# A decoder layer on eight cores: last stage in channel chunks over two banks, token difference by a matmul, all engines' calls in a new order

## The chip, the cores and the metric

The kernel runs on the 8 cores of one Trainium2 chip, every core with two of the 16 sequences. The metric is the device time of the slowest core in microseconds. Engines are named as in the profile: PE (TensorE matmul), PEld (its weight loads), DVE (VectorE), ACT (ScalarE), POOL (GpSimd), SP (SyncE, which here only issues DMAs).

## What is computed

x has 16 sequences of 100 tokens by 256 channels, ctx 361 tokens by 256. Three blocks follow each other, each with a residual and a layer norm over the channels:

```python
x = _layernorm(x + _L0_attn_ref(x, ...))          # 8 heads, each row keeps its 10 largest scores, gated mix with a distilled copy
x = _layernorm(x + _L0_xattn_ref(x, ctx_1024, ...)) # 16 heads of 16 against the 361 context tokens
x = _layernorm(x + _L0_ffn_ref(x, ...))
# the last one:
x_prev = jnp.concatenate([jnp.zeros((B, 1, C), x.dtype), x[:, :-1, :]], axis=1)
xr = mu_r * x + (1.0 - mu_r) * x_prev
xk = mu_k * x + (1.0 - mu_k) * x_prev
r = jax.nn.sigmoid(jnp.einsum('btc,dc->btd', xr, W_r))
k = jnp.einsum('btc,dc->btd', xk, W_k)
out = r * jnp.einsum('btc,dc->btd', jnp.square(jax.nn.relu(k)), W_v)
```

All is float32.

## The kernel before

The two sequences of a core (b = 0 and 1) go through the same stages, interleaved. Every engine has its own list of calls, written out by hand; an engine works through its list in that order and waits at a call until the semaphores that it names have come. Nothing is moved at run time, so the lists decide who waits for whom. PSUM is eight banks of 512 floats, and a bank's next writer waits for the last reader of what was there.

The stages, with the names of the calls:

- Projections: `project_qk(k, c)` makes q (k=0) or k (k=1) of both sequences, channel chunk c of 128, from the transposed x (L636). Each of the four is two fp32 matmuls, and an fp32 matmul is two rows of the trace, so four rows. ACT adds q's bias (L376), DVE k's (L1236). `scores1` (L648) and `evac_s1` (L383) follow.
- First attention on DVE: for each half of four heads a round of `top8`, `neg_max`, `without_top8`, `next8` (L1106, L1112, L1116, L1122), then `keep` (L1130), which masks the exponentials that ACT made (`exps1`, L432). PE turns them (`turn_p1`, L719), multiplies (`values1`, L729); `inverse1`, `attended1` (L1136, L1141), `turn_a1`, `distil`, `mix1` (L1150), `out1` (L754), `residual1` (L1156) and the layer norm `stats`, `mean_var`, `guard`, the power on POOL (L324), `norm` (L1100). In between PE makes the keys and values of the context (`project_k2` L687, `project_v2` L703), and ACT evacuates the keys twice, rounded (`high_k2`, L410) and whole (`evac_k2`, L415). POOL subtracts them (`low_keys`, L306). SP then copies both into `kstack` by 12 DMAs per sequence (L246): eight when the rounded keys are there, and behind them four when the low ones are.
- Second attention: x is turned (`turn_norm`, `evac_x1T`), `project_q2` (L770), `high_q2`, `low_q2` (L1160), `select_q2` (L787, L788), spread on ACT (`spread_first`, L470) and DVE (`spread_second`, L1167). For each of 16 heads `scores_max` on PE (L806) needs all of that sequence's `kstack`, and `head_max` on DVE (L1174) takes its largest. After four heads `max_row` (L821) and `evac_mrow` (L474) put the maxima in place; then for 12 units `scores2` (L840), `exp2` (L485) and `values2` (L855). At the end `evac_oT` (L489), `turn_out` (L867), `inverse2`, `attended2` (L1180, L1185), `turn_a2`, `evac_aT2` (L495), `out2` (L880), `residual2` (L1192), layer norm.
- Last stage: `turn_norm(b, 1, ..)` (L761), `evac_x2T` (L501) behind a column of zeros, `shift` (L1197) takes the difference of neighbouring tokens, `shifted` makes xk and xr (L1204), `mix_k` (L888), `relu_k` (L506), `square` (L1209), `mix_r` (L897), `tanh_r` (L511), `mix_out` (L906), `receive` (L1215), `residual3` (L1220), layer norm, and the output DMA (L260).

`fill` calls put matmuls on zeros into places where PE would stand idle: 20 in six groups, beside 6 of `keep_busy` and 10 of `keep_warm_last`.

Of the kernel before, what the change touches and what calls it, by code (L numbers as in the profile page):

```python
# [16 lines left out]
ALU = mybir.AluOpType  # L17
# [43 lines left out]
def decoder_layer(nc, x, xT, ctxT, wpack, vecs, rows, wd, wg, wgp, eye, out):  # L61
    es = ExitStack()
    with es:
# [23 lines left out]
        OUT2 = 6  # L87
        MISC = (1, 3)
        RK = (MISC[0], 7)
        FF = (MISC[0], 2)  # L90

# [20 lines left out]
        def v(name):  # L112
# [63 lines left out]
        x2T = per_seq(sb, "x2T", [P, C, 1 + S])  # L176
        dx = per_seq(sb, "dx", [P, C, S])
# [14 lines left out]
        warm_ok, ones_ok, vx_ok, x2z_ok, stack_ok, minus_ok = (  # L192
            sem(n) for n in ("warm_ok", "ones_ok", "vx_ok", "x2z_ok", "stack_ok", "minus_ok"))
# [71 lines left out]
        def _(pool):  # L265
# [86 lines left out]
        def _(act):  # L352
# [134 lines left out]
            def evac_oT(b):  # L487
                act.wait_ge(pv2_ps[b], UNITS)
                act.activation(oT[b][:].rearrange("p c q -> p (c q)"), ps[:, OUT2, 0:NG * S], ACT.Copy  # L489
                               ).then_inc(oT_ok[b], 1)  # L490

            def evac_aT2(b):
                act.wait_ge(aT2_ps[b], 1)
                for c in range(C):
                    act.activation(aT2[b][:, c], ps[:, MISC[b], c * S:(c + 1) * S], ACT.Identity, bias=v(f"bv2_{c}")  # L495
                                   ).then_inc(aT2_ok[b], 1)

            def evac_x2T(b):
                act.wait_ge(x2T_ps[b], 1)
                act.wait_ge(x2z_ok, b + 1)  # L500
                act.activation(x2T[b][:, :, 1:1 + S], ps[:, MISC[b], 0:C * S].rearrange("p (c q) -> p c q", c=C), ACT.Copy  # L501
                               ).then_inc(x2T_ok[b], 1)

            def relu_k(b):
                act.wait_ge(kf_ps[b], 1)
                act.activation(kr[b][:].rearrange("p c q -> p (c q)"), ps[:, MISC[b], D:D + C * S], ACT.Relu  # L506
                               ).then_inc(kr_ok[b], 1)

            def tanh_r(b):
                act.wait_ge(r_ps[b], 1)  # L510
                act.activation(th[b][:], ps[0:S, RK[b], 0:D], ACT.Tanh, scale=0.5).then_inc(th_ok[b], 1)  # L511

# [5 lines left out]
            evac_s1(0, 1)  # L518
            exps1(0, 0, 2)
            exps1(0, 2, 4)  # L520
            half_gate_bias()
# [876 lines left out]
```

## Time and profile before

| | us |
|---|---|
| median of 3 runs | 86.17 (85.95 to 87.23) |
| the profiled run's own time | 86.11 |
| its slowest core, core 6, first to last instruction | 84.1 |
| the other cores' spans | 80.6 to 83.7 |

| engine (core 6) | busy us | share |
|---|---|---|
| PE | 71.9 | 86% |
| DVE | 53.0 | 63% |
| ACT | 41.7 | 50% |
| POOL | 21.0 | 25% |

A row of the timeline gives the start in us from the first instruction, the length, engine and line, operation, the tile written and the tiles read, and how many instructions were merged; a bracket tells how long the engine had stood idle and who released it. Rows of PE overlap, since matmuls are pipelined. The time of 86.11 is the span of core 6 and 2.0 us around it.

### The profile page before, as it was taken

To read this page: it belongs to the slowest core of one execution; us is meant where nothing else is said; L and a number is where in the kernel's file an instruction comes from. 1 tells how busy PE (TensorE), PEld (TensorE's weight loads), DVE (VectorE), ACT (ScalarE), POOL (GpSimd) and SP (SyncE) were. 2 spreads that over 40 slices of the span, in tenths; PEclk is the share of its full clock that TensorE was granted. 3 is DMA by queue.
4 is the path that set the end of the run, shared out by engine and by line. 5 is a ranking of instruction groups with operands and counts; after the bars stand their busy time and mean duration, and the time that the engine had idled before them with its cause. 6 is when DMAs were issued, how large, how long until landed. Compare 5 with 4: busy or idle time off the path is not lost.

```text
span 84.1 us, 1745 instructions; the slowest of 8 cores (80.6 to 84.1 us)
## 1 busy us (share of the span) xinstructions
PE 71.9 (86%) x607; PEld 52.9 (63%) x612; DVE 53.0 (63%) x193; ACT 41.7 (50%) x108; POOL 21.0 (25%) x40
## 2 busy tenths in 40 slices
PE   4927988799999999999999967999999999699800
PEld 1306953574787777886778756788888748347400
DVE  5602139999931599449999535989732572777560
ACT  0700328464955847883446889139798424111100
POOL 7999900311390024007006000000000200200230
PEclk9999579999999999999999999999999999999997
DMA  0989999971004665015625000000000000000002
GB/s 0 230 148 281 300 290 270 314 244 74 0 13 103 146 146 132 0 44 140 156 66 129 0 0 0 8 0 0 0 0 8 0 0 4 0 8 0 0 15 83
DMA packets 4608, 7.04 MB, mean 84 GB/s; under 512 B 808, under 2 KB 3120, under 8 KB 4472
## 3 DMA queue, kind: packets, MB, share of 16 engines
q1 hardware_dynamic: 3656, 5.53, 25.4%
q10 hardware_dynamic: 944, 1.41, 6.0%
q8 instruction: 5, 0.08, 0.4%
q14 instruction: 3, 0.02, 0.1%
HBM read 4.51 MB, written 0.20 MB: 56 GB/s over the span
## 4 chain that ended last, share of the span: by engine, by line
PE 51%; DVE 24%; DMA 7%; issue 7%; ACT 6%; POOL 1%; POOLq 1%; DVEq 0%
DMA w<-in_wpack 7%; PE ps L636 6%; PE ps L703 5%; PE ps L806 5%; PE ps L840 4%; PE ps L855 4%; DVE m L1174 4%; PE ps L687 3%; PE ps L888 3%; PE ps L729 3%; DVE rest L1130 3%; DVE top L1106 2%; PE ps L770 2%; PE ps L754 2%; PE ps L880 2%
## 5 line engine op out<-in xcount | busy, mean ns | idle before, releaser
L1174 DVE TENSOR_REDUCE m<-ps 100x1 fp32r<-100x361 f32 x32 | 15.2, 526 | 1.6 <-PE ps L806 1.5
L324 POOL TENSOR_TENSOR rstd<-var,mhalf 100x1 f32<-100x1 f32 x6 | 3.5, 580 | 42.9 <-DVE var L1096 42.9
L485 ACT ACTIVATE pe<-ps 121x400 f32<-121x400 f32 x24 | 10.8, 507 | 1.1 <-PE ps L840 0.9
L806 PE MATMUL ps<-kstack,qstack 128*100 128x362 f32 x32 | 9.9, 368 | 0.2 <-ACT qstack L470 0.2
L840 PE MATMUL ps<-qstack,kstack 128*121 128x200 f32 x48 | 8.3, 285 | 0.0
L840 PEld LDWEIGHTS ps<-qstack,kstack 128*121 128x121 f32 x48 | 6.8, 184 | 0.4 <-issue 0.2
L474 ACT ACTIVATE qstack<-ps 1x400 fp32r<-1x400 f32 x8 | 3.9, 492 | 6.1 <-PE ps L821 6.0
L703 PE MATMUL ps<-w,ctx 128*121 128x256 f32 (+1 forms) x24 | 6.7, 386 | 0.0
L636 PE MATMUL ps<-xT_sb,w 128*128 128x200 f32 x16 | 4.6, 466 | 2.0 <-DMA w<-in_wpack 2.0
L306 POOL TENSOR_TENSOR kl<-kt,kh 128x361 fp32r<-128x361 f32 x4 | 3.8, 954 | 8.8 <-ACT kt L415 8.7
L687 PE MATMUL ps<-ctx,w 128*128 128x361 f32 x16 | 6.0, 475 | 0.0
L636 PEld LDWEIGHTS ps<-xT_sb,w 128*128 128x128 f32 x16 | 3.8, 260 | 3.2 <-DMA xT_sb<-in_xT 2.8
L806 PEld LDWEIGHTS ps<-kstack,qstack 128*100 128x100 f32 x32 | 4.8, 166 | 1.4 <-DVE m L1174 0.5
L432 ACT ACTIVATE e<-s,negm 100x100 f32<-100x100 f32 x16 | 4.8, 369 | 1.5 <-DVE negm L1112 1.5
L855 PE MATMUL ps<-pe,vx 121*32 121x100 f32 x192 | 5.2, 251 | 0.4 <-DVE qstack L1167 0.4
L267 POOL MEMSET kstack<- 32x2888 f32 x2 | 4.9, 2502 | 0.3 <-POOLq L1390 0.3
L855 PEld LDWEIGHTS ps<-pe,vx 121*32 121x32 f32 x192 | 4.1, 109 | 1.3 <-ACT pe L485 0.6
L1167 DVE TENSOR_SCALAR qstack<-ps,vec 128x400 fp32r<-128x400 f32 x4 | 2.4, 630 | 3.7 <-PE ps L788 3.7
L618 PE MATMUL ps<-warm 128*128 128x512 bf16 x16 | 4.4, 380 | 0.2
L1130 DVE SCALAR_TENSOR_TENSOR rest<-s,top,e 100x100 f32<-100x100 f32 x16 | 4.6, 347 | 0.1
L612 PE MATMUL ps<-warm 128*128 128x512 bf16 x8 | 3.6, 626 | 1.2 <-DVE warm L1224 1.2
L703 PEld LDWEIGHTS ps<-w,ctx 128*121 128x121 f32 (+1 forms) x24 | 3.9, 184 | 0.7
(122 smaller groups left out, 142.4 us busy)
## 6 DMA issues: line engine op xcount, KB each, us to landing
kstack<-kh SPq DMA_DIRECT2D x16, 90.2 KB, 2.2
w<-in_wpack SPq DMA_DIRECT2D x5, 256.0 KB, 10.8
w<-in_wpack SPq DMA_DIRECT2D x1, 1024.0 KB, 14.4
ctx<-in_ctxT ACTq DMA_DIRECT2D x2, 361.0 KB, 11.5
kstack<-kl SPq DMA_DIRECT2D x8, 90.2 KB, 2.2
w<-in_wpack ACTq DMA_DIRECT2D x2, 256.0 KB, 9.9
xT_sb<-in_xT SPq DMA_DIRECT2D x1, 200.0 KB, 5.7
x_sb<-in_x SPq DMA_DIRECT2D x1, 200.0 KB
```

The lines of the kernel that those rows point to most:

```text
L267: pool.memset(kstack[b][TOP:P, :, 0:SC].bitcast(F32), 1.0).then_inc(stack_ok, 1)
L432: act.activation(e1[b][:, h], s1[b][:, h], ACT.Exp, bias=negm1[b][:, h:h + 1], scale=SCALE1).then_inc(e1_ok[b], 1)
L485: act.activation(pe2[:, (UNITS * b + u) % SLOTS], scores, ACT.Exp, scale=SCALE2).then_inc(exp_ok[b], 1)
L618: pe.matmul(ps[:, bank, :], warm[:, 0:P], warm[:], start=True, stop=True)
L636: last = pe.matmul(ps[:, QK1[n][c], 0:NB * S], W[n][:, i, c * P:(c + 1) * P], xT_sb[:, i].rearrange("p b s -> p (b s)"), start=(i == 0), s ...
L687: mm = pe.matmul(ps[:, K2[u], 0:SC], W["k2"][:, i, u * P:(u + 1) * P], ctx[:, b, i], start=(i == 0), stop=(i == C - 1))
L703: mm = pe.matmul(ps[0:n, V2[b][kc // 2], (kc % 2) * D:(kc % 2 + 1) * D], ctx[:, b, i, kc * KEYS:kc * KEYS + n], W["v2"][:, i], start=(i == ...
L806: pe.matmul(ps[0:S, MAX[(H2 * b + h) % len(MAX)], 0:SCR], qstack[b][:, g, t * S:(t + 1) * S], kstack[b][:, g, 0:SCR], start=True, stop=Tru ...
L840: last = pe.matmul(ps[0:KEYS, EXPS[u % NX], i * QW:(i + 1) * QW], kstack[b][:, 2 * g + i, kc * KEYS:(kc + 1) * KEYS], qstack[b][:, 2 * g + i],
L855: last = pe.matmul(ps[VW2 * j:VW2 * (j + 1), OUT2, g * S:(g + 1) * S], vx[b][:, kc, H4 * g + j], pe2[:, (UNITS * b + u) % SLOTS, j // 2, ( ...
L1130: dve.scalar_tensor_tensor(p1[b][:, h], s1[b][:, h], top2[b][:, h, TOPK - 9:TOPK - 8], e1[b][:, h], ALU.is_ge, ALU.mult).then_inc(p1_ok[b], 1)
L1174: dve.tensor_reduce(m2[b][:, h, 0:1], ps[0:S, MAX[(H2 * b + h) % len(MAX)], 0:SC], AX.X, ALU.max).then_inc(max_ok[b], 1)
```

## The change

The last stage and the end of the second attention are cut along the channels: chunk k of `inverse2`, `attended2`, `turn_out`, `turn_a2`, `evac_aT2`, `out2`, `relu_k`, `square` and `mix_out` is a call of its own, and the two chunks lie in two banks of PSUM (`TURN2`, `KF`). For sequence 1 `evac_oT` too comes in two halves. The token difference is no more a DVE subtraction on the turned x: POOL makes a 100x100 matrix `step` once (minus one on the diagonal, one beside it), and `turn_x2` multiplies it with the normed x right behind the two transposes, two fp32 matmuls of 128x100 per sequence. `shifted` reads that product from PSUM. The zero column and its memset go. The lists of all engines are in a new order from the projections on. The number of fillers stays: 20, 6 and 10.

```diff
-        OUT2 = 6
-        MISC = (1, 3)
-        RK = (MISC[0], 7)
-        FF = (MISC[0], 2)
+        OUT2 = ((6, 6), (6, 7))
+        TURN2 = ((1, 2), (6, 7))
+        Y2 = (1, 0)
+        XT2 = (1, 6)
+        STEP2 = (3, 7)
+        KF = ((2, 4), (4, 5))
+        R2 = (1, 3)
+        FF = (2, 0)
...
+            def one_step():
+
+                pool.tensor_scalar(step[:, 0:1], ident[0:S, 0:1], -1.0, None, ALU.mult).then_inc(step_ok, 1)
+                pool.tensor_tensor(step[:, 1:S], ident[0:S, 0:S - 1], ident[0:S, 1:S], ALU.subtract).then_inc(step_ok, 1)
...
+            def evac_oT(b, k):
+
+                act.wait_ge(pv2_ps[b], UNITS if b == 0 else UNITS // C * (k + 1))
+                g = slice(0, NG) if b == 0 else slice(k * NG // C, (k + 1) * NG // C)
+                act.activation(oT[b][:, g].rearrange("p c q -> p (c q)"),
+                               ps[:, OUT2[b][k], g.start * S:g.stop * S], ACT.Copy).then_inc(oT_ok[b], 1)
...
-            def relu_k(b):
-                act.wait_ge(kf_ps[b], 1)
-                act.activation(kr[b][:].rearrange("p c q -> p (c q)"), ps[:, MISC[b], D:D + C * S], ACT.Relu
-                               ).then_inc(kr_ok[b], 1)
+            def relu_k(b, c):
+                act.wait_ge(kf_ps[b], c + 1)
+                act.activation(kr[b][:, c], ps[:, KF[b][c], 0:S], ACT.Relu).then_inc(kr_ok[b], 1)
...
+            def turn_out(b, k):
+                pe.wait_ge(oT_ok[b], k + 1 if b > 0 else 1)
                 if b == 0:
                     pe.wait_ge(max_ok[NB - 1], H2)
-                else:
-                    pe.wait_ge(exp_ok[b], UNITS)
-                for g in range(NG):
-                    last = pe.transpose(ps[0:S, MISC[b], g * P:(g + 1) * P], oT[b][:, g], ident[:])
+                for g in range(k * NG // C, (k + 1) * NG // C):
+                    last = pe.transpose(ps[0:S, TURN2[b][k], (g % C) * P:(g % C + 1) * P], oT[b][:, g], ident[:])
...
+            def turn_x2(b):
+
+                pe.wait_ge(ln[1][b], 6)
+                pe.wait_ge(step_ok, 2)
...
+                    last = pe.transpose(ps[:, XT2[b], c * S:(c + 1) * S], xn[1][b][:, c * P:(c + 1) * P], ident[0:S, 0:S])
+                last.then_inc(x2T_ps[b], 1)
+                if b == 0:
+                    pe.wait_ge(exp_ok[NB - 1], UNITS - 2)
                 for c in range(C):
...
+                    last = pe.matmul(ps[:, STEP2[b], c * S:(c + 1) * S], xn[1][b][:, c * P:(c + 1) * P], step[:],
+                                     start=True, stop=True)
+                last.then_inc(x2T_ps[b], 1)
...
+            def mix_k(b, c):
+                if b == 0 and c == 1:
+                    pe.wait_ge(exp_ok[NB - 1], UNITS - 1)
+                for i in range(C):
+                    pe.wait_ge(shift_ok[b], i + 1)
+                    last = pe.matmul(ps[:, KF[b][c], 0:S], W["k"][:, i, c * P:(c + 1) * P], xk[b][:, i], start=(i == 0),
+                                     stop=(i == C - 1))
...
+            def mix_out(b, i):
+                if b == 0 and i == 0:
+                    pe.wait_ge(kr_ok[b], 1)
+                pe.wait_ge(ka_ok[b], i + 1)
+                mm = pe.matmul(ps[0:S, FF[b], 0:D], ka[b][:, i], W["v"][:, i], start=(i == 0), stop=(i == C - 1))
+                if i == C - 1:
+                    mm.then_inc(f_ps[b], 1)
...
             warm_up()
             project_qk(0, 0)
-            project_qk(0, 1)
             project_qk(1, 0)
             project_qk(1, 1)
+            project_qk(0, 1)
             scores1(0, 0)
...
-            def shift(b):
+                dve.tensor_tensor(y[1][b][:], ps[0:S, Y2[b], 0:D], xres[b][:], ALU.add).then_inc(ln[1][b], 1)
+
+            def shifted(b, dst, k):
                 dve.wait_ge(x2T_ok[b], 1)
-                dve.tensor_tensor(dx[b][:], x2T[b][:, :, 0:S], x2T[b][:, :, 1:1 + S], ALU.subtract
-                                  ).then_inc(shift_ok[b], 1)
-
-            def shifted(b, dst, k):
-                dve.wait_ge(shift_ok[b], 1)
+                dve.wait_ge(x2T_ps[b], 2)
                 dve.wait_ge(before_ok, 1)
                 for c in range(C):
-                    dve.scalar_tensor_tensor(dst[b][:, c], dx[b][:, c], before[:, k + c:k + c + 1], x2T[b][:, c, 1:1 + S],
-                                             ALU.mult, ALU.add).then_inc(shift_ok[b], 1)
-
-            def square(b):
-                dve.wait_ge(kr_ok[b], 1)
-                dve.tensor_tensor(ka[b][:], kr[b][:], kr[b][:], ALU.mult).then_inc(ka_ok[b], 1)
+                    dve.scalar_tensor_tensor(dst[b][:, c], ps[:, STEP2[b], c * S:(c + 1) * S],
+                                             before[:, k + c:k + c + 1], x2T[b][:, c], ALU.mult, ALU.add
+                                             ).then_inc(shift_ok[b], 1)
...
+            def square(b, c):
+                dve.wait_ge(kr_ok[b], c + 1)
+                dve.tensor_tensor(ka[b][:, c], kr[b][:, c], kr[b][:, c], ALU.mult).then_inc(ka_ok[b], 1)
```

PE, at the projections (`q1_in`, `k1_in`: the weights of q and k have landed). Before:

```order
L636 MATMUL ps<-xT_sb,w 128x200 [waits q1_in,xT_in]
L636 MATMUL ps<-xT_sb,w 128x200 x3
L636 MATMUL ps<-xT_sb,w 128x200 [waits k1_in,xT_in]
L636 MATMUL ps<-xT_sb,w 128x200 x3
L648 MATMUL ps<-k,q 100x100 [waits k1_ok,q1_ok]
```

And in the changed kernel, at the same place of PE:

```order
L650 MATMUL ps<-xT_sb,w 128x200 [waits q1_in,xT_in]
L650 MATMUL ps<-xT_sb,w 128x200
L650 MATMUL ps<-xT_sb,w 128x200 [waits k1_in,xT_in]
L650 MATMUL ps<-xT_sb,w 128x200 x5
L662 MATMUL ps<-k,q 100x100 [waits k1_ok,q1_ok]
```

The second projection of q moved from ahead of the two of k to behind them: six matmuls, not four, now stand behind the landing of k's weights.

ACT, where the second attention begins (`kh` rounded keys, `kt` whole keys, `qstack` of 128 partitions the spread queries, of 1 partition a row of maxima, `pe` exponentials). Before:

```order
L410 ACTIVATE kh<-ps,vec 128x361
L470 ACTIVATE qstack<-ps,vec 128x2x2x100 x2
L415 ACTIVATE kt<-ps,vec 128x361
L443 ACTIVATE aT<-ps,vec 128x100 x2
L451 ACTIVATE aTc<-aT,gbd 128x100 x2
L474 ACTIVATE qstack<-ps 1x400 x2
L485 ACTIVATE pe<-ps 121x400 x3
L456 ACTIVATE x1T<-ps 128x200
L485 ACTIVATE pe<-ps 121x400
L474 ACTIVATE qstack<-ps 1x400
L463 ACTIVATE qh<-ps,bq 128x100 x2
```

Now:

```order
L431 ACTIVATE vx<-ps 121x32x16
L435 ACTIVATE vx<-ps 119x16x16
L420 ACTIVATE kh<-ps,vec 128x361
L480 ACTIVATE qstack<-ps,vec 128x2x2x100 x2
L425 ACTIVATE kt<-ps,vec 128x361
L466 ACTIVATE x1T<-ps 128x200
L484 ACTIVATE qstack<-ps 1x400
L473 ACTIVATE qh<-ps,bq 128x100 x2
L495 ACTIVATE pe<-ps 121x400 x2
L484 ACTIVATE qstack<-ps 1x400
```

Sequence 1's first attention (`aT`, `aTc`) has left this place for an earlier one, and its x1T and qh stand ahead of the first exponential. The last evacuation of context values (`vx`) and the last rounded keys (`kh`) stand right ahead of the first spread.

DVE, from the layer norm of sequence 1's first attention to the head maxima. Now:

```order
L1124 BN_STATS st_1<-y_1 100x6 [waits ln0_1]
L1128 BN_AGGR mv_1<-st_1 100x2 [waits ln0_1]
L1132 TENSOR_SCALAR var_1<-mv_1 100x1 [waits ln0_1]
L1136 TENSOR_SCALAR xn_1<-y_1,mv_1,rstd_1 100x256 [waits ln0_1]
L1203 TENSOR_SCALAR qstack<-ps,vec 128x2x2x100 [waits select_ps0]
L1203 TENSOR_SCALAR qstack<-ps,vec 128x2x2x100
L1210 TENSOR_REDUCE m<-ps 100x1 [waits m2_ok,max_ps0]
L1210 TENSOR_REDUCE m<-ps 100x1 [waits max_ps0] x9
```

Before, the rows of L1088 to L1100 for sequence 1 stood between the head maxima of sequence 0; now no head maximum comes ahead of them.

## Rows read from the trace of the kernel before

**Rows 1.** The page: busy time and share of the span by engine.

```profile
PE 71.9 (86%) x607; PEld 52.9 (63%) x612; DVE 53.0 (63%) x193; ACT 41.7 (50%) x108; POOL 21.0 (25%) x40
```

**Rows 2.** Busy time by stretch, core 6; PE's granted clock is third from the end.

```profile
7.00:8.00 1.00, 1.00 (x7) 1.00 (x7) 0.06 (x1) 0.00 (x0) 1.00 (x4) 1.00 0.97 299
8.00:9.00 1.00, 1.00 (x5) 0.68 (x4) 0.00 (x0) 0.54 (x2) 0.97 (x1) 0.51 1.03 286
```

**Rows 3.** Timeline, core 6: k's weight DMA, its time to landing, weight loads.

```profile
1.19 0.42 SPq L229 DMA_DIRECT2D w<-in_wpack  x1
...
DMA to landing us min/median/max: 7.1/7.1/7.1
...
6.74 1.31 PEld L636 LDWEIGHTS ps<-xT_sb,w 128*128 128x128 f32 x8 [2.84 <-DMA xT_sb<-in_xT]
8.37 2.50 PEld L636 LDWEIGHTS ps<-xT_sb,w 128*128 128x128 f32 x8 [0.32 <-issue]
```

**Rows 4.** The same projections on core 4 and on core 2.

```profile
8.26 1.31 PEld L636 LDWEIGHTS ps<-xT_sb,w 128*128 128x128 f32 x8 [0.39 <-issue]
...
6.56 4.34 PE L636 MATMUL ps<-xT_sb,w 128*128 128x200 f32 x16 [1.75 <-DMA w<-in_wpack]
```

**Rows 5.** Timeline, core 6, DVE in the first attention.

```profile
12.40 0.76 DVE L1106 MAX8 top<-s 100x8 f32<-100x100 f32 x4 [0.53 <-ACT s L383]
15.11 1.22 DVE L1130 SCALAR_TENSOR_TENSOR rest<-s,top,e 100x100 f32<-100x100 f32 x4
...
27.02 0.55 DVE L1150 SCALAR_TENSOR_TENSOR mixT<-ps,gate,aTc 128x100 f32<-128x100 f32 x2 [2.04 <-PE ps L746]
```

**Rows 6.** The chain that ended last: start, us, what; a key chunk, a value chunk, project_q2.

```profile
24.78 0.61 PE ps L687 x2
...
25.56 0.45 PE ps L703 x2
...
46.39 1.06 PE ps L770 x8
```

**Rows 7.** Timeline, core 6, DVE in the second attention.

```profile
36.81 1.18 DVE L1167 TENSOR_SCALAR qstack<-ps,vec 128x400 fp32r<-128x400 f32 x2 [1.40 <-PE ps L788]
...
59.19 1.43 DVE L1174 TENSOR_REDUCE m<-ps 100x1 fp32r<-100x361 f32 x3 [0.18 <-PE ps L806]
```

**Rows 8.** Timeline, core 6, ACT: first and last of the exponentials.

```profile
43.79 0.50 ACT L485 ACTIVATE pe<-ps 121x400 f32<-121x400 f32 x1
...
64.82 0.90 ACT L485 ACTIVATE pe<-ps 121x400 f32<-121x400 f32 x2 [0.28 <-PE ps L840]
```

**Rows 9.** Key copies of sequence 1, core 6: issues, and time to landing.

```profile
36.03 4.42 SPq L246 DMA_DIRECT2D kstack<-kh  x7
41.13 3.61 SPq L246 DMA_DIRECT2D kstack<-kl  x4
...
kstack<-kl SPq DMA_DIRECT2D x8, 90.2 KB, 2.2
```

**Rows 10.** Timeline, core 6, from the end of the second attention.

```profile
66.92 0.50 ACT L489 ACTIVATE oT<-ps 128x400 f32<-128x400 f32 x1 [1.19 <-PE ps L855]
69.35 0.58 ACT L495 ACTIVATE aT<-ps,vec 128x100 f32<-128x100 f32 x2 [1.54 <-PE ps L873]
71.43 0.42 DVE L1192 TENSOR_TENSOR y<-ps,xres 100x256 f32<-100x256 f32 x1 [1.62 <-PE ps L880]
73.43 0.41 DVE L1100 TENSOR_SCALAR xn<-y,mv,rstd 100x256 f32<-100x256 f32 x1 [0.44 <-POOL rstd L324]
74.73 0.37 DVE L1197 TENSOR_TENSOR dx<-x2T 128x200 f32<-128x200 f32 x1
...
75.75 1.14 PE L888 MATMUL ps<-xk,w 128*128 128x100 f32 x8
...
77.71 1.11 PE L906 MATMUL ps<-w,ka 128*100 128x256 f32 x4
81.36 0.41 DVE L1100 TENSOR_SCALAR xn<-y,mv,rstd 100x256 f32<-100x256 f32 x1 [0.44 <-POOL rstd L324]
```

More of the change, by code:

```diff
@@ new lines, in _ @@
+            project_v2(0, 0, 1)
+            project_v1(1, 1)
+            project_v2(0, 1, 0)
+            turn_a1(0)
+            project_k2(0, 1, 1)
+            project_v2(0, 1, 1)
+            turn_p1(1, 0)
+            distil(0)
+            project_k2(1, 0, 0)
+            turn_p1(1, 1)
+            project_k2(1, 0, 1)
+            out1(0)
+            values1(1, 0)
+            values1(1, 1)
+            project_v2(1, 0, 1)
+            project_k2(1, 1, 0)
+            turn_a1(1)
+            project_v2(1, 1, 0)
@@ L959, in _ @@
+            project_v2(1, 1, 1)
+            project_v2(0, 2, 0)
+            turn_norm(0, 0, MISC1[0], 256, x1T_ps)
+            distil(1)
+            project_v2(0, 2, 1)
+            project_q2(0)
+            out1(1)
+            project_v2(1, 2, 0)
+            project_v2(1, 2, 1)
+            project_k2(1, 1, 1)
             select_q2(0, 0)
             select_q2(0, 1)
-            values1(1, 1)
+            fill(MISC1[1], 4, ln[0][1], 1)
             scores_max(0, 0)
@@ L1009, in _ @@
             values2(0, 3)
+            values2(0, 4)
             scores_max(1, 3)
+            scores2(0, 9)
             scores_max(1, 4)
+            scores2(0, 10)
+            scores2(0, 11)
             scores_max(1, 5)
-            values2(0, 4)
+            scores_max(1, 6)
+            max_row(1, 0)
+            scores_max(1, 7)
             values2(0, 5)
@@ L1016, in _ @@
             values2(0, 7)
-            values2(0, 8)
-            scores_max(1, 6)
-            max_row(1, 0)
-            scores_max(1, 7)
-            scores2(0, 11)
             scores_max(1, 8)
+            scores2(1, 0)
             scores_max(1, 9)
-            scores2(1, 0)
             scores_max(1, 10)
@@ L1027, in _ @@
             max_row(1, 1)
-            scores2(1, 2)
             scores_max(1, 11)
-            scores_max(1, 12)
+            values2(0, 8)
             values2(0, 9)
@@ L1057, in _ @@
             values2(1, 5)
+            turn_a2(0, 0)
+            turn_a2(0, 1)
+            scores2(1, 9)
+            scores2(1, 10)
+            scores2(1, 11)
+            turn_out(1, 0)
+            out2(0, 0)
+            out2(0, 1)
             values2(1, 6)
@@ L1261, in _ @@
             guard(0, 0)
-            without_top8(1, 1)
+            inverse1(1)
+            attended1(1)
             norm(0, 0)
-            next8(1, 1)
-            keep(1, 4, 8)
+            mix1(1)
             low_q2(0, 0)
+            residual1(1)
             low_q2(0, 1)
+            stats(1, 0)
+            mean_var(1, 0)
+            guard(1, 0)
+            norm(1, 0)
             spread_second(0)
-            inverse1(1)
             head_max(0, 0)
-            attended1(1)
             head_max(0, 1)
@@ L1280, in _ @@
             head_max(0, 8)
-            residual1(1)
-            stats(1, 0)
-            mean_var(1, 0)
-            guard(1, 0)
             head_max(0, 9)
+            low_q2(1, 0)
+            low_q2(1, 1)
             head_max(0, 10)
-            norm(1, 0)
             head_max(0, 11)
@@ L1318, in _ @@
             norm(0, 1)
-            shift(0)
-            inverse2(1)
-            attended2(1)
+            inverse2(1, 1)
+            attended2(1, 1)
             shifted(0, xk, C)
```

330 lines of the change are left out of this document (150 added, 180 removed).

## The prediction

> **What bounds the kernel now.** I began with the page: PE is busy for 86% of the 84.1 us span, DVE for 63% [rows 1]. That share is an average over stages with different limits, so next came the timeline, stage by stage. Three stretches are to be seen. In the first, up to about 28 us, the path goes through the weights' landing, the projections and then DVE: a round of `top8` to `next8` on four heads runs from 12.40 to 15.11, and its four `keep` masks take 1.22 us [rows 5]; four rounds of 2.7 and sixteen masks of 0.3 are 15.5 us in all. In the second, 28 to 67 us, PE, DVE and ACT are within a few us of each other. Head maxima begin behind the spread at 36.81 + 1.18 = 38.0 and run to 59.19 + 1.43 = 60.6 at 0.477 us each [rows 7], which is 15.3 us of work in 22.6; exponentials run from 43.79 to 65.72 at 0.47 each [rows 8], 24 of them in 21.9. Neither engine is full; each waits for the next in the lists. In the third, from oT of sequence 1 at 66.92 to the last norm's end at 81.77, it is one dependent chain: evacuate, turn, multiply, norm, turn, difference, mix, square, mix, norm [rows 10]. After it come 2.3 us of output DMA inside the span.
>
> I work on core 6, the slowest, and against its own run: 86.11 us, 2.0 above its span. The median of the runs is 86.17, so 0.06 is added at the end.
>
> **The change, part 1: the projections.** On core 6 k's weights are issued at 1.19 and land 7.1 us later, at 8.3. The weight loads of the two q projections take 1.31 us from 6.74, then PE stands for 0.32 and goes on at 8.37 [rows 3]; core 4 does the same, with 0.39 of waiting [rows 4]. So on late cores the landing of k's weights sets the time, and q's second projection fits ahead of it for nothing. The change puts it behind. Its price is one projection: 1.31/2 = **+0.65 us** at full clock. `scores1` needs it, and DVE's chain hangs on `scores1`, so it goes on the path. What hid it before was the landing. Where q's first projection alone lasts until the landing it costs nothing: core 2 took 4.34 us for the sixteen rows without a break [rows 4], in which q needed longer than the landing.
>
> Core 6 also shows another thing: the granted clock is 1.00 from 7 to 8 us and 0.51 from 8 to 9 [rows 2], that is 2.4 and then 1.2 GHz, after PE had waited 2.84 us for x [rows 3]. The last eight weight loads then took 2.50 us instead of 1.31. At that level the moved projection costs not 0.65 but 1.25 us. I take 0.65, since core 4 at the same place kept 1.31, and hold 1.25 as the upper bound; zero is the lower.
>
> **Part 2: DVE's first attention.** All of sequence 1's masks now come ahead of `mix1(0)`. DVE is then busy without a gap from 12.40 for 10.8 + 4.4 + 0.6 (`inverse1`, `attended1`) and reaches `mix1(0)` at about 28.0, not at 27.02 [rows 5]. In exchange sequence 1's second half is not left for after `norm(0,0)`.
>
> **Part 3: from `mix1` to the head maxima.** PE goes through its new list without a break from 26.6: four key chunks at 0.61, seven value chunks at 0.45 and `project_q2` at 1.06 [rows 6], which with both `out1` (0.86 each, two value chunks), `turn_p1`, `values1`, `distil` and the turns is 11.6 us, to the last key chunk at 38.2. `select_q2(0,0)` waits for sequence 1's context values, whose last evacuation comes at 38.15. ACT then makes the last rounded keys and spreads, until 40.0; DVE, after sequence 1's norm, spreads from 39.6 to 40.8. So the first head maximum is at 40.85 instead of 38.0 [rows 7]: 2.8 us later. But behind it DVE has less left. Before, 22.6 us held 15.3 of maxima and 4.5 of other work (`attended1` 0.6, `mix1` 0.55, residual and norm 1.6, `low_q2` 0.55, spread 1.2) and 2.8 of waits. Now 15.3 + 0.55 + 1.2 = 17.05 stand there. I lay the three lists side by side from 40 us on with the durations of the rows. DVE waits for PE in three places: about 0.9 after the first maximum of sequence 1, 0.6 for the maxima's banks behind `values2(0,8)` to `(0,11)`, 0.7 in small pieces. Its last maximum ends at 40.85 + 17.05 + 2.2 = 60.1, against 60.6.
>
> Within this lies a new near-collision. Rounded keys of sequence 1 are ready at 38.9 rather than at about 36.0. Their eight DMAs and the four of the low keys are issued from 36.03 to 44.74 before [rows 9], 8.7 us, and the last lands 2.2 later. Now that gives 38.95 + 8.7 + 2.2 = 49.8. `scores_max(1,0)` could go at 48.9, so PE stands 0.9 us, with `max_row(0,3)` and four `scores2` behind it; ACT waits for those. It is in the walk.
>
> ACT's exponentials begin at 45.2 (behind `max_row(0,0)`, its evacuation and qh of sequence 1) against 43.79, and have 17.3 us of work to the end of the last one: 24 at 0.47, seven rows of maxima at 0.49, a spread, oT one and a half times, aT. The walk finds 2.5 us of waits and ends at 65.0; before it was 65.72 [rows 8], with 4.6 of waits. PE, with `turn_out(1,0)` and `out2(0)` among the last values, ends its last `values2` at 65.7; before it was 66.8, just ahead of oT at 66.92 [rows 10]. So **-1.05 us**. This is the weakest term: 23 us of PE work stand behind 39.95, so 62.9 is the floor, and if DVE and ACT wait as much as before it is 67.0.
>
> **Part 4: the last stage.** E is the end of the last `values2` (66.8 before). Four fillers (0.85) now stand ahead of `turn_out(1,1)`, so its first result comes at E+1.25, as before (1.3). Residual and norm of sequence 0 begin later, at E-1.1, since `out2(0)` is later; its norm ends at E+1.6 and `attended2(1,1)`, behind it on DVE, at E+2.1. `out2(1,1)` also waits behind `turn_x2(0)` and an evacuation; y of sequence 1 is ready at E+3.95, but DVE is in `shifted(0)` until E+4.2, so `residual2(1)` ends at E+4.65, against 71.85 - 66.8 = 5.05. That saves 0.4. The difference: two transposes, then two fp32 matmuls, no such row before, by the nearest (four of 128x100 in 1.14 [rows 10]) 0.5 for two; the evacuation runs beside them. Before, `shift` cost 0.37 and its wait [rows 10]. That saves 0.2, and PE is ready for `turn_x2(1)` only at E+6.85, 0.1 to 0.2 late. Reading the product from PSUM costs `shifted` 0.55 for two, as the like of it in `mix1` [rows 5]. Cut in chunks, the first relu starts after half of `mix_k`. A chunk of 128x100 costs ACT 0.29 (aT, 0.58 for two [rows 10]), so two chunks cost it 0.58, and the first is done when the second half of `mix_k` ends. The squares (0.23 each, DVE) end at E+10.2, and of `mix_out(1)` (1.11 with its end, [rows 10]) only the second half comes after them. f is ready at E+10.95; before 78.82 - 66.8 = 12.0. `guard(0,2)` behind `receive(1)` takes 0.15 back. The last norm ends at E+14.0 against 81.77 - 66.8 = 15.0: **-1.0 us**, bounds 0.3 (all waits of DVE doubled) to 1.5 (none).
>
> Sum: 0.65 - 1.05 - 1.0 = -1.4; 86.11 - 1.4 = 84.7, and with 0.06 for the median **84.8 us**.
>
> The TensorE clock in the Trainium skill: TensorE: Matmul & The Clock Gate, Part 1, says that the throttled clock is the default, activity releases it and idling brings it back. By that rule the longer stand of PE between the first projection and k's landing speaks against the change: the drop that core 6 shows would come again or come on more cores, and the sum would be 84.8 + 0.6 = 85.4. By core 4's row it stays 84.8.
>
> **Rivals.**
> 1. *The middle packs better.* The keys' DMAs are issued in less time, or spread earlier, and land by 48.7; PE's stand of 0.9 is gone, and the slowest core is one like core 2, for which the projection costs nothing: 84.8 - 0.9 - 0.65 = 83.2, and 82.6 with a last stage at its bound. For it: 17 us of DVE and ACT work in 25 us leave room. Against it: the lists wait in order. Chance 0.27.
> 2. *Slower: keys of sequence 1 land late.* Place: `scores_max(1,0)`. Price: one us for each by which the landing passes 49.8, for PE's list is in order and all of sequence 1's maxima stand behind it. With 1.2 us more until the rounded keys are ready (ACT behind context values) and 0.8 more of issue, 84.8 + 2.0 = 86.8, slower than before. It decides from a landing at 51.2 on. Against it: seven of the twelve are on their way while PE is busy. Chance 0.12.
> 3. *The clock.* As above, 1.2 GHz through all projections on the slowest core: 85.4. For it: core 6 shows it before. Chance 0.15 (part of "within 2%").
> 4. *The last stage gives its gain back*, since DVE serves both sequences in one list, and the middle gains nothing: 86.11 + 0.65 - 0.3 = 86.4. Chance 0.10.
>
> The forecast itself has 0.36, with its own range 84.0 to 85.6.
>
> **How the numbers follow.** A change of 2% (1.7 us) is about what a measurement of this kernel can tell from none. Faster by more than that is below 84.45: all of rival 1 (0.27) and some two fifths of the forecast's own range (0.15), 0.42. Slower, over 87.9: the far end of rival 2 and a mishap in rival 4, 0.06. Within: 0.52. The range 82.9 to 86.8 leaves out the better third of rival 1 and the worse half of rivals 2 and 4.
>
> **What would show it.** Part 1: on late cores the weight loads of L650 split four and twelve, not eight and eight, and `scores1` starts 0.65 later. Part 3: first head maximum near 41 us, exponentials from 45, last maximum near 60; a wait of PE before the first L820 of sequence 1, released by a DMA. Part 4: 14.0 to 14.2 us from the last `values2` to the last norm's end. The prediction fails if the waits of ACT between its first and last exponential differ from 2.5 us by more than 1.5, or if the start of the slowest core moves.

## The result and the profile after

The changed kernel takes **83.16 us** (median of 4 runs, 82.98 to 83.33) against 86.30 of the kernel before beside it: ratio 0.965, 95% interval 0.962 to 0.969. The forecast was 84.8, so the sign was right and the gain, 3.1 us, about twice the 1.4 of its sum. In some executions one die runs slower at a lower granted clock, or the time is over 1.5% above the fastest of the same kernel; ratios leave these executions out, medians and lists of times do not. The profiled run took 82.98; its slowest core is core 4, with a span of 80.9. Of the page, busy time by engine and the chain by engine:

```profile
PE 71.0 (88%) x620; PEld 53.6 (66%) x620; DVE 53.4 (66%) x197; ACT 43.3 (54%) x111; POOL 21.6 (27%) x40
...
PE 59%; DVE 11%; DMA 11%; SPq 10%; issue 3%; ACT 2%; POOL 1%; POOLq 1%
```

Busy time has hardly moved (PE 71.9 to 71.0, DVE 53.0 to 53.4 [rows 1]): what went is waiting. Three points cut the span: the first `scores1` row (s), the end of the last `values2` (E), and the last norm's end.

| us | start to s | s to E | E to last norm's end | rest | span |
|---|---|---|---|---|---|
| before, core 6 | 11.34 | 55.50 | 14.93 | 2.3 | 84.1 |
| forecast | 12.0 | 54.4 | 14.0 | 2.3 | 82.7 |
| after, core 4 | 11.55 | 53.69 | 13.33 | 2.3 | 80.9 |

The last stage takes 13.33 or 13.34 on each of the eight cores (14.93 before); s to E takes 52.99 to 53.85 on them (55.27 to 56.00 before), and s lies anywhere from 8.05 to 11.55, by when a core's data land and at which pace it runs its projections.

**Projections.** The rows that answer to [rows 2, 3], core 4: timeline, then busy time by stretch (PE's granted clock third from the end).

```profile
5.83 0.64 PEld L650 LDWEIGHTS ps<-xT_sb,w 128*128 128x128 f32 x4 [1.92 <-DMA xT_sb<-in_xT]
7.64 3.67 PEld L650 LDWEIGHTS ps<-xT_sb,w 128*128 128x128 f32 x12 [1.18 <-issue]
```

```profile
7.00:8.00 1.00, 0.33 (x1) 0.36 (x2) 0.00 (x0) 0.28 (x1) 1.00 (x3) 0.86 0.96 321
8.00:9.00 1.00, 1.00 (x4) 1.00 (x4) 0.00 (x0) 0.15 (x1) 0.95 (x2) 0.50 1.07 278
```

The loads split four and twelve, PE stands for 1.18, and behind the stand the clock is at 0.50 (1.2 GHz) from 7.7 to 11.2. From the loads' resumption to s are 3.9 us; core 6 before, also at 0.50, had 8.37 to 11.34, 3.0. So the order costs 0.9 there, where the prediction's upper bound was 1.25, and an earlier landing (loads resumed at 7.64, not 8.37) hides 0.7 of it.

**The middle.** DVE, core 4, answering to [rows 5, 7]:

```profile
12.59 0.76 DVE L1142 MAX8 top<-s 100x8 f32<-100x100 f32 x4 [1.50 <-ACT s L393]
...
25.61 1.94 DVE L1166 SCALAR_TENSOR_TENSOR rest<-s,top,e 100x100 f32<-100x100 f32 x8
27.77 0.55 DVE L1186 SCALAR_TENSOR_TENSOR mixT<-ps,gate,aTc 128x100 f32<-128x100 f32 x2 [0.22 <-PE ps L760]
...
39.55 1.18 DVE L1203 TENSOR_SCALAR qstack<-ps,vec 128x400 fp32r<-128x400 f32 x2
40.74 3.79 DVE L1210 TENSOR_REDUCE m<-ps 100x1 fp32r<-100x361 f32 x8
...
46.10 2.94 DVE L1210 TENSOR_REDUCE m<-ps 100x1 fp32r<-100x361 f32 x6
48.95 1.17 DVE L1203 TENSOR_SCALAR qstack<-ps,vec 128x400 fp32r<-128x400 f32 x2
...
52.32 2.35 DVE L1210 TENSOR_REDUCE m<-ps 100x1 fp32r<-100x361 f32 x5 [0.88 <-PE ps L820]
...
57.54 1.93 DVE L1210 TENSOR_REDUCE m<-ps 100x1 fp32r<-100x361 f32 x4 [0.82 <-PE ps L820]
```

The first head maximum is at 40.74 (38.0 before) and the last ends at 59.47 (60.62): the stretch of maxima takes 18.7 us instead of 22.6, where the prediction laid 19.25. ACT's exponentials, answering to [rows 8], then the key copies of sequence 1 and the wait for them, answering to [rows 9]:

```profile
45.11 1.01 ACT L495 ACTIVATE pe<-ps 121x400 f32<-121x400 f32 x2
...
52.52 0.90 ACT L495 ACTIVATE pe<-ps 121x400 f32<-121x400 f32 x2 [0.56 <-PE ps L854]
53.66 0.49 ACT L484 ACTIVATE qstack<-ps 1x400 fp32r<-1x400 f32 x1 [0.25 <-PE ps L835]
...
62.77 1.30 ACT L495 ACTIVATE pe<-ps 121x400 f32<-121x400 f32 x3
```

```profile
39.06 5.07 SPq L251 DMA_DIRECT2D kstack<-kh  x8
44.17 3.46 SPq L251 DMA_DIRECT2D kstack<-kl  x4
```

```profile
49.29 0.57 PE L820 MATMUL ps<-kstack,qstack 128*100 128x362 f32 x2 [0.40 <-DMA kstack<-kl]
```

PE waits for the low keys, landed at 49.3; 49.8 was forecast.

**The last stage**, core 4, E = 65.24 (the end of the last `values2`), answering to [rows 10]:

```profile
65.30 0.34 ACT L501 ACTIVATE oT<-ps 128x200 f32<-128x200 f32 x1 [1.23 <-PE ps L871]
...
66.13 0.41 DVE L1136 TENSOR_SCALAR xn<-y,mv,rstd 100x256 f32<-100x256 f32 x1 [0.66 <-POOL rstd L333]
...
67.36 0.61 PE L909 MATMUL ps<-step,xn 100*128 100x100 f32 x4
...
68.07 0.55 DVE L1239 SCALAR_TENSOR_TENSOR xk<-ps,before,x2T 128x100 f32<-128x100 f32 x2 [1.07 <-PE ps L909]
...
68.99 0.41 DVE L1232 TENSOR_TENSOR y<-ps,xres 100x256 f32<-100x256 f32 x1
...
70.93 0.41 DVE L1136 TENSOR_SCALAR xn<-y,mv,rstd 100x256 f32<-100x256 f32 x1 [0.21 <-POOL rstd L333]
...
71.66 0.61 PE L909 MATMUL ps<-step,xn 100*128 100x100 f32 x4
...
72.36 0.55 DVE L1239 SCALAR_TENSOR_TENSOR xk<-ps,before,x2T 128x100 f32<-128x100 f32 x2 [1.02 <-PE ps L909]
72.74 1.14 PE L918 MATMUL ps<-xk,w 128*128 128x100 f32 x8
...
73.47 0.25 ACT L516 ACTIVATE kr<-ps 128x100 f32<-128x100 f32 x1 [1.27 <-PE ps L918]
...
74.27 0.26 DVE L1245 TENSOR_TENSOR ka<-kr 128x100 f32<-128x100 f32 x1
...
74.58 1.03 PE L932 MATMUL ps<-w,ka 128*100 128x256 f32 x4
...
75.98 0.15 DVE L1132 TENSOR_SCALAR var<-mv 100x1 f32<-100x1 f32 x1
...
78.16 0.41 DVE L1136 TENSOR_SCALAR xn<-y,mv,rstd 100x256 f32<-100x256 f32 x1 [0.44 <-POOL rstd L333]
```

`residual2(1)` (y at 68.99) ends at E+4.16; E+5.0 before, E+4.65 forecast. The product f of sequence 1 ends at 75.61, E+10.37; 12.0 before, 10.95 forecast. The first relu (0.25, forecast 0.29) starts before `mix_k` has ended. `guard(0,2)` (0.15 at 75.98) overlaps the end of `receive(1)`, `residual3(1)` follows at 76.10, and from f to the last norm's end are 2.96 us as before (2.95), so it costs nothing.

### The profile page after: what moved, and what is told of

It is laid out like the page before. It is cut to its first block, busy times and chain, and to the rows that moved or that the text cites. A ratio compares the mean times of both kernels' runs of the same rounds, so it can differ in the third digit from the quotient of the medians.

```text
span 80.9 us, 1774 instructions; the slowest of 8 cores (77.4 to 80.9 us)
## 1 busy us (share of the span) xinstructions
PE 71.0 (88%) x620; PEld 53.6 (66%) x620; DVE 53.4 (66%) x197; ACT 43.3 (54%) x111; POOL 21.6 (27%) x40
## 3 DMA queue, kind: packets, MB, share of 16 engines
q10 hardware_dynamic: 944, 1.41, 6.1%
## 4 chain that ended last, share of the span: by engine, by line
PE 59%; DVE 11%; DMA 11%; SPq 10%; issue 3%; ACT 2%; POOL 1%; POOLq 1%
SPq L251 9%; DMA w<-in_wpack 8%; PE ps L717 6%; PE ps L871 6%; PE ps L650 5%; PE ps L854 5%; PE ps L701 5%; PE ps L820 4%; PE ps L743 3%; DVE rest L1166 3%; DMA kstack<-kl 3%; DVE top L1142 3%; PE ps L918 2%; DVE rest L1152 2%; PE ps L895 2%
## 5 line engine op out<-in xcount | busy, mean ns | idle before, releaser
L854 PE MATMUL ps<-qstack,kstack 128*121 128x200 f32 x48 | 7.8, 274 | 0.0
L650 PEld LDWEIGHTS ps<-xT_sb,w 128*128 128x128 f32 x16 | 4.3, 284 | 3.1 <-DMA xT_sb<-in_xT 1.9
L632 PE MATMUL ps<-warm 128*128 128x512 bf16 x20 | 5.4, 382 | 0.0
L386 ACT ACTIVATE q<-ps,vec 128x200 f32<-128x200 f32 x2 | 0.9, 427 | 7.0 <-DMA vec<-in_vecs 3.5
L626 PE MATMUL ps<-warm 128*128 128x512 bf16 x8 | 3.4, 608 | 1.2 <-DVE warm L1260 1.2
```

What stands on the lines that cost most here:

```text
L632: pe.matmul(ps[:, bank, :], warm[:, 0:P], warm[:], start=True, stop=True)
L650: last = pe.matmul(ps[:, QK1[n][c], 0:NB * S], W[n][:, i, c * P:(c + 1) * P], xT_sb[:, i].rearrange("p b s -> p (b s)"), start=(i == 0), s ...
L854: last = pe.matmul(ps[0:KEYS, EXPS[u % NX], i * QW:(i + 1) * QW], kstack[b][:, 2 * g + i, kc * KEYS:(kc + 1) * KEYS], qstack[b][:, 2 * g + i],
```

## The experiments

The theory going in: the gain is that of two independent parts, the middle's lists (about 2 us) and the last stage (1.6), less a projection on late cores. Code and rows left out are marked by `...`; a `#` in a cut is a remark, not code.

**1. Taking the change apart.** The whole change without the new place of the projection, measured twice:

```
             project_qk(0, 0)
+            project_qk(0, 1)
             project_qk(1, 0)
             project_qk(1, 1)
-            project_qk(0, 1)
```

> The changed kernel with one thing undone: both projections of q come ahead of the two of k again. Theory (k's landing sets the time of late cores): q's second projection fits ahead of the landing for nothing, so scores1 starts earlier on late cores by one projection, 0.5 to 0.6 us at full clock, and the time falls from 83.16 to about 82.6 us. In the weight loads of the projections the split is eight and eight. Rival (the order costs nothing, since the slowest core is one whose first projection alone lasts until the landing): 83.1 to 83.3 us.

> The changed kernel with the projections in the old order once more, in five rounds, since its first measurement had few undisturbed executions. Theory: the projection's 0.6 us come back where k's weights land late: 83.2 - 0.6 = 82.6, ratio to the kernel before 0.958. Rival (the start of the slowest core is set by something else): 83.2, ratio 0.965.

Measured: ratio 0.955 (0.942 to 0.969), then a median of 82.33 and 0.945 (0.935 to 0.955). Each ratio rests on two executions: 82.06 and 82.36 of four, and 80.63 and 81.59 of six, of which three more took 82.3 to 83.2. The changed kernel was repeated for comparison:

> The changed kernel itself once more, as the base line for the two measurements of it with the projections in the old order (ratios 0.955 and 0.945 to the kernel before). Theory: 83.2 us and a ratio of 0.965, so the moved projection costs the changed kernel 0.6 to 1.2 us. Rival (it costs nothing that can be measured, as in the kernel before, where it gave 1.002): a ratio of 0.955 or below here too.

It gave a median of 82.84 against 85.83 of before beside it, 0.965, without an interval. The direction is the theory's; how much the projection's old place is worth in the changed kernel is open between 0.5 us (the medians) and 1.7 (0.945 against 0.965 of 86). The same move alone in the kernel before:

> The kernel before with only the four projections in the new order (q of sequence 1 last). Theory: the moved projection lies behind k's weights on late cores, so the stretch from their landing to the first scores1 grows by 0.6 us (2.3 at full clock instead of 1.7), and nothing later takes it back: about +0.6 us, ratio 1.007. Rival (it is hidden, because the waits of the old lists between the masks and the head maxima take it up): ratio 1.000, with a stretch from the first scores1 to the last values2 shorter than 55.3.

Ratio 1.002 (0.998 to 1.006): +0.2 us, at most 0.5. That is the rival's figure, but not its mechanism: s to E is not shorter (55.5 to 56.0). At full pace the theory's stretch is there: core 0 resumes at 6.89 and has s at 9.12, 2.2 us, against 8.26 to 9.90, 1.6, on core 4 before. But the slowest core is not one at full pace. The same timeline's weight loads in e12, cores 0 and 2:

```profile
6.13 0.64 PEld L650 LDWEIGHTS ps<-xT_sb,w 128*128 128x128 f32 x4 [2.23 <-DMA xT_sb<-in_xT]
```

```profile
5.31 1.17 PEld L650 LDWEIGHTS ps<-xT_sb,w 128*128 128x128 f32 x4 [1.41 <-DMA xT_sb<-in_xT]
7.57 3.38 PEld L650 LDWEIGHTS ps<-xT_sb,w 128*128 128x128 f32 x12 [1.09 <-issue]
```

Core 2 takes 0.29 per load, core 0 0.16, though the granted clock reads 1.00 on both. Most cores begin at the slow pace and soon leave it. Where it holds for most of the sixteen loads, in this way or by a fall of the granted clock as on core 4 after, call the core half-paced. On half-paced cores s lies at 10.4 or later, on all others at 9.9 or earlier, and each of the fourteen profiles has one to four of them. With q first their sixteen loads last 4.1 to 5.2 us (2.7 at full pace), and PE stands between q and k on only one of 21 of them (core 6 before), so there is little to hide. With k early it stands on 13 of 16, for 0.4 to 1.5 us. Yet the latest s of a profile is 10.5 to 12.2 with q first (nine profiles, mean 11.2) and 11.2 to 11.6 with k early (five, mean 11.4). The difference of 0.2 is that of e9, but it is within the spread of the nine, so these runs do not show it apart from nothing.

The new last stage on the old lists (e2, the cut below against the kernel before), and the new lists with the old last stage (e3, which keeps the lines with a minus):

```
+            shifted(1, xk, C)
...
+            relu_k(1, 0)
+            relu_k(1, 1)
...
-            shift(1)
...
-            relu_k(1)
```

> One part alone: the last stage and its lists as changed (from scores2(1,6) of PE, exp2(1,7) of ACT and inverse2(0,0) of DVE on), and all lists ahead of them in the order of before. Theory (the parts add up): the stretch from the last values2 to the last norm's end is 13.3 to 13.5 us as in the changed kernel (14.9 before), the stretch ahead of it as before, and the time is 86.3 - 1.6 = 84.7 us. Rival (the last stage gains only because sequence 0 arrives in a better place by the new lists): the stretch stays over 14.3 us and the time at 85.5 us or more.

> The other part alone: the new order of all engines up to the last stage, with the old last stage and its old order. Theory (the parts add up): from the start of scores1 to the last values2 1.5 to 1.8 us less than before, the last stage at 14.9 us, and the time 86.3 - 1.6 = 84.7 us. Rival (new lists and the new last stage need each other): not below 85.7 us.

e2: ratio 0.977 (0.959 to 0.995); E to the end 13.33 or 13.34 on all cores, s to E 55.5 to 56.2 on seven. e3: 0.989 (0.981 to 0.998); 14.92 or 14.93, and s to E 53.1 to 54.8, mean 54.0. The last stage is independent of the middle to 0.01 us; its 1.6 us are 1.9% of 86, within e2's interval. The middle is not quite independent:

```
             project_qk(0, 0)    # e10: e3 with the projections in the old order
+            project_qk(0, 1)
             project_qk(1, 0)
             project_qk(1, 1)
-            project_qk(0, 1)
```

> Projections in the old order and the old last stage (14.93 us), with only the lists from scores1 to the last values2 in the new order. Theory: the middle alone is worth 1.8 to 2.0 us, so the stretch from the first scores1 to the last values2 is 53.5 (55.5 before) and the time 86.2 - 2.0 = 84.2, ratio 0.977. Rival (the gain seen so far in the middle hangs on the order of the projections, by which sequence 1's scores come early or late): the stretch stays at 54.5 or above, ratio 0.987.

s to E is 53.5 to 54.3, mean 53.9, and the last stage 14.93; the four runs took 83.0, 84.6, 84.7 and 89.9, too few for a ratio. The mean is nearer the theory's 53.5 than the rival's 54.5, but 0.4 short of it, and e3 has the same 54.0, so the projections' order is not what matters. The place is visible: from the last head maximum to E are 6.1 us in e3 and e10, 5.77 after. There the new last stage splits oT of sequence 1 and takes its first half ahead of the last exponentials, but which of its calls gives the 0.4 was not isolated. On the old lists the same calls gain nothing there: the stretch is 6.47 in e2 and 6.22 before. So of the middle's 2.0 (mean 55.5 to 53.5) 1.6 are its own lists, and 0.4 appear only with both parts together.

**2. The token difference.** With the matmul taken out and the old subtraction in its place, in an otherwise new kernel:

```
+            def shift(b):
...
+                dve.tensor_tensor(dx[b][:], x2T[b][:, :, 0:S], x2T[b][:, :, 1:1 + S], ALU.subtract)
...
             attended2(1, 1)
+            shift(0)
             shifted(0, xk, C)
```

> The changed kernel with the token difference as before: DVE subtracts the shifted x (128x200, 0.37 us and its wait, behind the evacuation) and the two fp32 matmuls per sequence are gone. Theory (the matmul saves what I summed): for sequence 1 the path from the transposes to xk is 0.2 us longer and PE is 0.5 us freer per sequence; the time rises by 0.1 to 0.3 us, to 83.3 to 83.5 us. Rival (the PE time of the matmuls is worth as much as the DVE time): no change, 83.1 to 83.2 us. Second rival (the difference by matmul is where the last stage's gain over my sum comes from): 83.8 us or more.

Ratio 0.976 (0.966 to 0.987), median 84.02, last stage 13.98 or 13.99 on every core: +0.65, more than the theory's 0.1 to 0.3. It is the second rival that holds, by its time (83.8 or more) and by its place. The DVE rows, core 4, E = 65.36:

```profile
68.06 0.37 DVE L1226 TENSOR_TENSOR dx<-x2T 128x200 f32<-128x200 f32 x1 [0.94 <-ACT x2T L508]
...
69.40 0.42 DVE L1222 TENSOR_TENSOR y<-ps,xres 100x256 f32<-100x256 f32 x1
...
71.47 0.41 DVE L1126 TENSOR_SCALAR xn<-y,mv,rstd 100x256 f32<-100x256 f32 x1 [0.44 <-POOL rstd L330]
...
73.13 0.56 DVE L1233 SCALAR_TENSOR_TENSOR xk<-dx,before,x2T 128x100 f32<-128x100 f32 x2
```

y of sequence 1 ends at E+4.46 instead of 4.16, its norm at E+6.52 instead of 6.10, and from there to xk are 1.25 us instead of 1.02. So 0.42 arise before sequence 1's difference comes at all: the subtraction of sequence 0 stands ahead of `residual2(1)` in DVE's list. A kernel with the subtraction for sequence 0 alone, and with q first as in e1, tests that:

```
+                    dve.wait_ge(shift_ok[b], 1)      # b == 0 only
...
+            shift(0)
```

> The kernel of e1 with the token difference on DVE for sequence 0 alone; sequence 1 keeps the matmul. e4 with both on DVE made the last stage 13.98 us instead of 13.33, where I had summed 0.2. Theory (sequence 0's difference lies on sequence 1's path too, since residual2(1) stands behind shifted(0) in DVE's list): this alone costs 0.4 us, 13.70 to 13.80 us, and the other 0.23 of e4 are sequence 1's own. Rival (the whole 0.65 is sequence 1's own, through its evacuation and the wait for it): 13.33 to 13.40 us.

Last stage 13.84, +0.51, against 0.65 for both. The row of y for sequence 1, core 4, E = 62.34:

```profile
66.51 0.42 DVE L1235 TENSOR_TENSOR y<-ps,xres 100x256 f32<-100x256 f32 x1
```

It ends at E+4.59, 0.13 later than in e4, so a part of the 0.51 is this kernel's own (the forecast was 13.70 to 13.80). Either way sequence 0's difference is the larger price, 0.4 to 0.5 of the 0.65, and sequence 1's 0.1 to 0.2.

**3. Chunks.** relu and square in one piece each, with both chunks of the product in one bank (from e1):

```
-            relu_k(1, 0)
-            relu_k(1, 1)
+            relu_k(1)
```

> The kernel of e1 with relu and square of the last stage each in one call of 128x200 per sequence again, behind the whole of mix_k, the product in one bank; everything else in chunks as changed. Theory (chunks let the first relu run beside the second half of mix_k and the first half of mix_out beside the second square): the last stage is 0.2 to 0.3 us longer than e1's 13.33, 13.55 to 13.65 us. Rival (two small calls cost what the overlap gives): 13.3 to 13.4 us.

The last stage takes 13.59, +0.26. Core 4's rows for sequence 1 show what the chunks avoid:

```profile
70.73 0.34 ACT L516 ACTIVATE kr<-ps 128x200 f32<-128x200 f32 x1 [1.72 <-PE ps L917]
71.10 0.37 DVE L1244 TENSOR_TENSOR ka<-kr 128x200 f32<-128x200 f32 x1 [0.59 <-ACT kr L516]
71.52 0.68 PEld L931 LDWEIGHTS ps<-w,ka 128*100 128x100 f32 x4 [0.39 <-DVE ka L1244]
```

In one piece 0.34 and 0.37 are dependent in full; in chunks only one of 0.25 and one of 0.26 stand behind the last of `mix_k`. That is 0.2 of the 0.26; whether one bank instead of two has a part in the rest was not tested.

**4. The keys of sequence 1.** Half of the high keys issued by ACT instead of SP, so that they land earlier:

```
+            def stack_high(j0, j1):
+                    act.dma_start(kstack[1][...], kh[1][PAIR * j:PAIR * (j + 1)])
...
             evac_k2(1, 1)
+            stack_high(0, 2)
             evac_x1T(1)
+            stack_high(2, 4)
```

> The kernel of e1 (changed kernel, both q projections first) with four of sequence 1's twelve key copies issued by ACT instead of SP, in two pairs beside evac_x1T(1), where ACT stands idle for over 2 us. Theory (SP's row of issues, 9.4 us behind the rounded keys, makes scores_max(1,0) wait 0.4 to 0.6 us for a DMA): the copies land about 2.5 us earlier, the wait is gone, scores1 to the last values2 falls from 53.3 to 52.8 us, and the time is 0.4 to 0.5 us under e1's 82.2. Rival (DVE's spread and its list bound that place, so PE's stand costs nothing): the stretch stays at 53.3 us. Second rival (four issues of 0.5 us on ACT push its first exponentials back): the stretch is longer, 53.6 us or more.

Ratio 0.956 (0.944 to 0.968), no better than e1, from which it starts. Timeline, core 4, PE and then DVE:

```profile
49.01 0.49 PE L831 MATMUL ps<-kstack,qstack 128*100 128x362 f32 x2
...
52.14 2.37 DVE L1221 TENSOR_REDUCE m<-ps 100x1 fp32r<-100x361 f32 x5 [0.42 <-PE ps L831]
```

PE's wait for the DMA is gone, and DVE's for PE halves (0.88 to 0.42). The head maxima now take 18.27 to 18.30 us on all cores; in the changed kernel 18.28 to 18.86. So the keys' landing costs nothing to 0.6 there. Yet s to E is 52.8 to 54.4, mean 53.6, against 53.3 in e1, and not the theory's 52.8: with the keys out of the way the stretch before the first maximum is longer (28.7 to 30.3, mean 29.6, against 28.7 to 29.9, mean 29.1, in e1). That is where the second rival put it, and its 53.6 is met by the mean; but the cores of one kernel differ by more than this, and whether ACT's four issues lengthen the stretch was not isolated.

**5. The fillers.** All twenty dummy matmuls out of e1's kernel (`keep_busy` and `keep_warm_last` stay):

```
-            fill(MISC1[0], 3, v1_ok, 1)
-            fill(MISC1[1], 4, ln[0][1], 1)
-            fill(MAX[2], 3, v2_ok[1], 1)
-            fill(MROW, 3, second_ok[0], 2)
-            fill(MROW, 3, mrow_ok[1], 3)
-            fill(MAX[2], 4, max_ok[1], H2)
```

> The kernel of e1 without the 20 fillers (six calls of fill) between the projections and the last stage; keep_busy and keep_warm_last stay. Theory (they stand in places where PE would wait anyway and the granted clock does not need them): the granted clock stays at 1.00 from 20 us on, scores1 to the last values2 within 0.2 us of 53.3, the last stage 13.1 to 13.3 us. Rival (they hold the clock up): in the places without them the granted clock falls to 0.5 in stretches and the time rises by 1 us or more.

Two of six runs, 82.25 and 82.70, are within 0.4 us of e1's 82.06 and 82.36 (ratio 0.965, 0.952 to 0.977), four take 85.8 to 87.3. In the profile, one of these four, six cores have s to E of 53.0 to 54.7, cores 2 and 6 58.1. Busy time by stretch, core 6 (PE's granted clock third from the end):

```profile
20.00:30.00 10.00, 9.69 (x35) 7.56 (x36) 6.75 (x40) 4.40 (x14) 0.95 (x1) 0.53 0.01 2
30.00:40.00 10.00, 10.00 (x67) 8.32 (x67) 3.91 (x11) 5.86 (x15) 3.17 (x4) 0.96 0.50 112
```

On both the clock stays at its lower level for some 10 us (20.5 to 30.8 on core 6), and s to E is about 4 us longer. Fillers cost next to nothing where PE waits anyway (the last stage is 13.32 without, 13.33 with), and they are worth their place, though they don't hold the clock for certain: core 6 of e2 has 0.50 from 15.8 to 19.2 us and s to E of 58.1, core 6 of e11 0.50 from 18.8 to 22.3 and 56.6.

## Why the prediction was right, and where it was not

The sign and the range of 82.9 to 86.8 held, the latter near its lower end. The time was 1.6 us too high: 83.16 lies outside the 84.0 to 85.6 that the text gives its own forecast, and in "faster by more than 2%", to which it gave 0.42 against 0.52 for "within". All three terms were mis-sized, to the same side.

- *Projections, +0.65.* The step that failed is the choice of core: "I take 0.65, since core 4 at the same place kept 1.31". Core 4 ran at full pace, where the price is 0.6 (e9), but the slowest core is a half-paced one, where rows show 0 (the sixteen loads go through, as on core 2 of [rows 4]) to 0.9 (the profiled core 4). s of the profiled run came only 0.2 later. That it was so little there is luck, since k's weights landed 0.7 earlier on that core; over all profiles the latest s differs by 0.2, within its spread.
- *The middle, -1.05*, of which the text said that it was the weakest. Measured -1.8. The first head maximum at s+29.5 was 29.2 (0.3). The stretch of maxima at 19.25 was 18.73: the waits were right (2.2 forecast, 2.1 in the rows), but neighbouring rows of DVE overlap at their ends (46.10 + 2.94 = 49.04, the next starts at 48.95), so the work was 16.6 and not 17.05. ACT's waits between its first and last exponential were 2.1 (0.17, 0.56, 0.25, 0.38, 0.29, 0.29 and 0.18) against 2.5. PE's stand for the keys, 0.9, was 0.4. From the last maximum to E are 5.77 instead of the 5.6 laid, 0.2 the other way. A slip of the working had no effect: 12.40 + 10.8 + 4.4 + 0.6 is 28.2 and not 28.0, while `mix1(0)` began at 27.77.
- *The last stage, -1.0.* Measured -1.6, past its bound of 1.5. The step that failed is the difference's 0.2. It was costed where it appears in sequence 1's chain, and e4 shows 0.65, of which e4's rows and e8 give 0.4 to 0.5 to sequence 0's, since DVE serves both in one list. `residual2(1)` ended at E+4.16 and not 4.65; with the subtraction in e4 it ends at 4.46, so 0.3 of this is the difference's. The other 0.2 stand with the norm of sequence 0, laid at E+1.6 and ended at E+1.3. `guard(0,2)` (0.15) cost nothing.
- *Rivals.* The first, 83.2, hits the time, but by luck: it takes 0.9 from the keys and 0.65 from the projection and leaves the last stage at -1.0. PE's stand for the keys gave 0.5, the projection 0.45, and 0.6 came from the last stage; the slowest core was not one like core 2 either. The second (landing at 51.2 or later) didn't come: 49.3. The third came in its condition and not in its time: the slowest core did run most of its projections at 1.2 GHz, but so it did before. The Trainium skill, TensorE: Matmul & The Clock Gate, Part 1, says that idling brings the throttled clock back; the traces agree in that each of the seven falls among the projections stands behind a stand of PE of 0.3 to 1.5 us (below). The fourth did not come: the last stage gave 1.6 and not 0.3.

## What to carry to other kernels

In a last stage that two items share, cost an operation once for every item whose path it stands on in the engine's list, and not only where it is used. Moving work off a shared in-order engine (here DVE) to one that stands idle there (PE) can pay more than what it saves in its own chain (0.65 against 0.2 here). The time is that of the latest core: price a move at the kernel's start on the cores that are late in the trace, and at their pace, not on the one whose rows are cleanest.

## What the runs showed of the hardware that was not expected

- Two kinds of slow projections. In one the granted clock falls to 0.50 between 7 and 12 us, each time after a first group at full pace and a stand: with q first on one core of 72 (core 6 before), where 22 stand, with k early on six of 40, where 37 stand, in four of five profiles. The length of the stand doesn't decide alone: in e9 core 1 fell behind one of 0.39 us and core 0 kept 1.00 behind one of 1.49.
- In the other, the commoner, the loads take 0.29 us each from the first on while the granted clock reads 1.00. The row of the clock does not show it; the duration of one load does, as does that of the warm-up matmuls ahead (on core 4 after, eight of them last 3.41 us, 0.43 each, and the four of the same form at 65.17 last 1.04, 0.26 each, with the clock's row at 1.00 both times). The Trainium skill, TensorE: Matmul & The Clock Gate, Part 1, says that what is issued first runs at 1.2 GHz and that how much of it does varies from run to run. The rows agree in that which cores stay slow changes with every run. But it is no pure chance: with both kinds together, of the 56 cores whose first load starts before 5.3 us four are half-paced, of the 56 that start later 33. Among the late starters it is not simply the latest: in e12 core 2, which waited 1.41 us for x, is half-paced, and core 0, which waited 2.23, is not.
- The last stage repeats to 0.01 us on eight cores and from kernel to kernel, while s differs by over 3 us between cores of one run. Differences of 0.1 us are to be read there, stage by stage, and nowhere in the total time.
